# A bias product issued one pass later, and four small steps placed earlier in their engines' orders, in an attention and spectral-filter kernel

### Which function is being tuned?

```python
xg = x.reshape(b, GROUPS, c // GROUPS, h, w)
mu, var = xg.mean(axis=(2, 3, 4)), xg.var(axis=(2, 3, 4))
hn = ((xg - mu) * rsqrt(var + EPS)).reshape(b, c, h, w) * norm_w + norm_b
q, k, v = (conv1x1(hn, w_, b_).reshape(b, c, n) for w_, b_ in ((wq, bq), (wk, bk), (wv, bv)))
att = softmax(einsum('bci,bcj->bij', q, k) * c ** -0.5, axis=2)
out = einsum('bcj,bij->bci', v, att).reshape(b, c, h, w)
x = x + conv1x1(out, wp, bp)
```

### What was edited?

It has five parts. (1) `group_norm_bias` for image b is issued in pass b itself, at step 4 just ahead of `group_norm_mean(b + 1)`, where it was issued in pass b - 1 at step 6; for image 0 it moves from step 1 to step 4. On DVE `bias_of(b)` moves with it, to step 4 behind `row_sum(b, 4)`; `residual` now waits for `v_bv`, and `group_norm_c` waits until the product has read the old GB. (2) `out_project(p, 0)` loses its wait for `v_bv`, and `out_project(p, 1)` waits in its place for the third group-norm step of image b + 1 (GS read out of the bank). (3) `group_norm_b` moves ahead of `row_sum(b, 5)` on DVE, and `rstd` ahead of `scale(b, 5)` on POOL. (4) `out_hi(p, 0)` moves ahead of `exp(b, 1)` on ACT, and `out_lo(p, 0)` ahead of `row_sum(b, 1)` on DVE. (5) In the last pass PE's wait for `v_xl` at step 4 now stands too, where it was made only with a next image.

```diff
--- before.py
+++ after.py
@@ -475,14 +475,13 @@
 
                 pe.wait_ge(s["v_ol"], 2 * p + h + 1)
                 if h == 0:
-                    pe.wait_ge(s["v_bv"], p + 2 if nxt else B)
                     if is_later(p):
 
                         pe.wait_ge(s["a_ur"], p + 1)
                 else:
                     pe.wait_ge(s["v_xl"], 2 * p + 1)
                     if nxt:
-                        pe.wait_ge(s["v_bv"], p + 3)
+                        pe.wait_ge(s["v_gn"], 6 * p + 15)
                 d_ = slice(h * HALF, (h + 1) * HALF)
                 for n, (a, r) in enumerate(passes(WH[:, VI, :], WL[:, VI, :],
                                                   HNH[:, d_], HNL[:, d_])):
@@ -638,17 +637,18 @@
                         if t == 4:
                             values(p, 1, 2, pv=pv)
                     else:
-                        if t == 1:
-                            group_norm_bias(0)
                         if t == 3:
                             pe.wait_ge(s["d_mlp"], 16 * 4)
                             mm(bank(PV_BANK)[0:NF, W1S_AT:W1S_AT + HID],
                                MISC[0:NK, M_SEL:M_SEL + NF], W1[:], True, True)\
                                 .then_inc(s["p_w1s"], 1)
-                    if nxt and t == 4:
+                    if t == 4:
                         if prev:
                             pe.wait_ge(s["v_xl"], 2 * p + 1)
-                        group_norm_mean(b + 1, MISC_BANK)
+                        if cur:
+                            group_norm_bias(b)
+                        if nxt:
+                            group_norm_mean(b + 1, MISC_BANK)
                     if nxt and t == 5:
                         group_norm_variance(b + 1, MISC_BANK)
                     if prev and t == 5:
@@ -656,8 +656,6 @@
                             rt(0)
                         values(p, 1, 3, pv=pv)
                     if t == 6:
-                        if nxt:
-                            group_norm_bias(b + 1)
                         if prev:
                             out_project(p, 1, nxt)
                         if cur:
@@ -891,10 +889,9 @@
                         et_hi(b, t - 2)
                     if prev and t == 1:
                         et_hi(p, 7)
+                        out_hi(p, 0)
                     if cur:
                         exp(b, t)
-                    if prev and t == 1:
-                        out_hi(p, 0)
                     if t == 2 and not cur:
 
                         act.wait_ge(s["d_syn"], 32)
@@ -1016,6 +1013,7 @@
 
                 if is_later(n):
                     dve.wait_ge(s["v_gao"], n)
+                    dve.wait_ge(s["p_bv"], n)
                 dve.wait_ge(s["g_gn"], n + 1)
                 TS(GA[:], GD[:], VEC[:, 0:1], None, ALU.mult).then_inc(s["v_gn"], 1)
                 dve.wait_ge(s["v_gn"], 6 * n + 4)
@@ -1113,6 +1111,7 @@
             def residual(p, h):
 
                 dve.wait_ge(s["p_op"], 2 * p + h + 1)
+                dve.wait_ge(s["v_bv"], p + 1)
                 dve.wait_ge(s["g_x1"], 2 * p + 1)
                 STT(out=T[:, h * HALF:(h + 1) * HALF], in0=bank(MISC_BANK),
                     scalar=BV[:, bass.ds(p, 1)], in1=X[:, bass.ds(p * N + h * HALF, HALF)],
@@ -1196,27 +1195,28 @@
                     if nxt and t == 2:
                         dve.wait_ge(s["d_xs"], 16 * (B - 1))
                         stats(b + 1)
+                    if nxt and t == 5:
+                        group_norm_b(b + 1, MISC_BANK)
+                    if prev and t == 1:
+                        out_lo(p, 0)
                     if cur:
                         row_sum(b, t)
                     if nxt and t == 2:
                         stats_end()
+                    if cur and t == 4:
+                        if nxt:
+                            dve.wait_ge(s["p_gn1"], b + 2)
+                        bias_of(b)
                     if nxt and t == 4:
                         group_norm_a(b + 1, MISC_BANK)
-                    if nxt and t == 5:
-                        group_norm_b(b + 1, MISC_BANK)
-                    if prev and t == 1:
-                        out_lo(p, 0)
                     if prev and t == 5:
                         if not cur:
                             rt_lo(0)
                         out_lo(p, 1, pv)
                     if nxt and t == 6:
                         hn(b + 1)
-                        bias_of(b + 1)
                     if prev and t == 6:
                         residual(p, 1)
-                    if not prev and t == 2:
-                        bias_of(0)
                     if not prev and t == 3:
                         dve.wait_ge(s["p_w1s"], 1)
                         dve.tensor_copy(W1S[:], bank(PV_BANK)[0:NF, W1S_AT:W1S_AT + HID])\
@@ -1488,14 +1488,14 @@
                         hn_lo(b + 1)
                     if prev and t == 7:
                         keep_x1(p, 1)
+                    if nxt and t == 5:
+                        rstd(b + 1)
                     if cur:
                         scale(b, t)
                     if prev and t == 3:
                         keep_x1(p, 0)
                     if not cur and t == 3:
                         rst(0)
-                    if nxt and t == 5:
-                        rstd(b + 1)
 
             attention(image, pool)
```

### What did one profiled run look like?

How to read it: one execution, slowest core, us unless ns; L and a number is a source line. 1 busy time by engine, 2 the same in 40 slices (tenths; PEclk the granted TensorE clock), 3 DMA queues, 4 the chain that set the end, 5 groups by cost and what they waited for, 6 DMA issues and landing times.

```text
span 495.7 us, 7021 instructions
## 1 busy us (share of the span) xinstructions
PE 424.1 (86%) x2263; PEld 355.8 (72%) x2263; DVE 320.9 (65%) x575; ACT 255.1 (51%) x450; POOL 233.2 (47%) x169
## 2 busy tenths in 40 slices
PE   2687997999799889979997998899995339999996
PEld 2465875888587778758885877787874238888884
DVE  3576787648558854876485588548734553377774
ACT  1565665646455744655464557446652223245552
POOL 0476357336714761563367147516611242456753
PEclk9988998899899989988998999899999755599999
DMA  6900100100010010001000100100125000012122
GB/s 187 351 1 2 43 1 0 44 0 0 0 42 0 0 42 0 0 0 42 0 0 1 42 0 0 43 1 1 24 83 123 0 1 0 1 43 85 42 86 85
DMA packets 6094, 17.54 MB, mean 35 GB/s; under 512 B 1632, under 2 KB 2272, under 8 KB 5856
## 3 DMA queue, kind: packets, MB, share of 16 engines
q1 hardware_dynamic: 4784, 16.70, 9.8%
q10 hardware_dynamic: 1296, 0.66, 0.4%
HBM read 13.16 MB, written 4.19 MB: 35 GB/s over the span
## 4 chain that ended last, share of the span: by engine, by line
PE 67%; DVE 16%; ACT 8%; issue 5%; POOL 1%; DMA 1%; DVEq 0%; ACTq 0%
PE PS L386 52%; PE PS L450 6%; PE PS L505 6%; DVE NMX L1082 6%; ACT E L816 4%; DVE HNL L1109 2%; ACT HNH L794 2%; PE PS L496 1%; DVE ETL L1097 1%; DMA X<-in_x 1%; DVE K L1353 1%; PE PS L527 1%; DVE XTF L1056 1%; ACT ETH L825 1%; POOL E L1446 1%
## 5 line engine op out<-in xcount | busy, mean ns | idle before, releaser
L1446 POOL TENSOR_TENSOR E<-E,RI 128x1024 f32<-128x1024 f32 x64 | 124.6, 1947 | 157.4 <-DVE RI L1087 157.4
L1082 DVE TENSOR_REDUCE NMX<-PS 128x1 f32<-128x1024 f32 x64 | 78.1, 1220 | 59.0 <-PE PS L386 59.0
L825 ACT ACTIVATE ETH<-PS 128x512 fp32r<-128x512 f32 x128 | 69.6, 596 | 59.4 <-PE PS L450 59.0
L816 ACT ACTIVATE E<-PS,NMX 128x1024 f32<-128x1024 f32 x64 | 71.5, 1117 | 42.2 <-DVE NMX L1082 42.0
L1097 DVE TENSOR_TENSOR ETL<-PS,ETH 128x512 fp32r<-128x512 f32 x128 | 82.1, 683 | 8.4 <-ACT ETH L825 7.6
L450 PE MATMUL PS<-MISC,E 128*128 128x128 f32 x512 | 67.4, 275 | 2.1 <-POOL E L1446 2.1
L450 PEld LDWEIGHTS PS<-MISC,E 128*128 128x128 f32 x512 | 59.7, 142 | 12.4 <-POOL E L1446 3.4
L386 PE MATMUL PS<-ETH,VH 128*128 128x512 f32 x128 | 57.2, 447 | 4.8 <-DVE HNL L1109 4.5
L386 PE MATMUL PS<-ETH,VL 128*128 128x512 f32 x128 | 53.1, 415 | 0.0
L386 PE MATMUL PS<-ETL,VH 128*128 128x512 f32 x128 | 53.0, 414 | 0.0
L386 PE MATMUL PS<-KH,QH 128*128 128x512 f32 x128 | 43.7, 424 | 1.9 <-ACT E L816 1.1
(11 more groups left out here) (188 smaller groups left out, 797.5 us busy)
## 6 DMA issues: line engine op xcount, KB each, us to landing
XTF<-in_xt SPq DMA_DIRECT2D x8, 512.0 KB, 3.3
X<-in_x SPq DMA_DIRECT2D x7, 512.0 KB, 9.4
out<-X SPq DMA_DIRECT2D x7, 512.0 KB, 2.6
E<-in_gam SPq DMA_DIRECT2D x1, 1488.4 KB, 8.8
R<-in_ana SPq DMA_DIRECT2D x1, 1320.0 KB, 5.6
E<-in_syn SPq DMA_DIRECT2D x1, 752.0 KB, 4.3
X<-in_x ACTq DMA_DIRECT2D x1, 512.0 KB, 4.9
XTF<-in_syn SPq DMA_DIRECT2D x1, 512.0 KB, 5.2
```

Source lines behind the costliest of these rows:

```text
L816: act.activation(E[:, (t % 4) * N:(t % 4 + 1) * N], s_bank(t), ACT.Exp, bias=NMX[:, t % 2:t % 2 + 1], accum_out=RS[:, t % 4:t % 4 + 1]).th ...
L825: act.activation(et[:, h, 4 * k:4 * k + 4, i * P:(i + 1) * P], bank(ET_BANK + k).rearrange("p (j n) -> p j n", j=4), ACT.Copy).then_inc(s[ ...
L1082: dve.tensor_reduce(NMX[:, t % 2:t % 2 + 1], s_bank(t), AX.X, ALU.max, negate=True)\
L1446: TT(e, e, RI[:, t % 4:t % 4 + 1].broadcast_to([P, N]), ALU.mult)\
```

### How fast was the old version?

| | |
|---|---|
| median of 3 runs | 494.8 us (494.48 to 496.82) |
| the profiled execution | 497.48 us, of which its span is 495.7 us |
| PE matmuls busy | 424.1 us (86%) |
| DVE, ACT, POOL busy | 320.9 (65%), 255.1 (51%), 233.2 us (47%) |
| share of the chain that ended last | PE 67%, DVE 16%, ACT 8% |
| granted TensorE clock, mean | 0.921 of full speed |

### What did the forecast say?

PE was taken as bound by its waits for GB and BV and the half clock behind them. Gains of 31.8 (loop) + 2.8 (pass 0) + 0.6 (pass 7) - 0.2 (pass 8) = 35.0 from 497.48 gave 462.5 us, range 458 to 467.

### Did it help?

The edit saved 6.5% of the run time.

| | before | after |
|---|---|---|
| median | 494.84 us (4 runs, 494.48 to 496.82) | 462.91 us (4 runs, 462.83 to 463.13) |
| ratio, 95% interval | | 0.9348 [0.9323, 0.9373] |
| the profiled execution | 497.48 us, span 495.7 | 462.83 us, span 461.0 |

What follows compares the result with a forecast made beforehand.

Steps and rivals of the forecast that it cites:

- The two waits of step 6: PE's waits for GB (1.54 us) and BV (1.89 us) in step 6 go, 3.43 us per pass.
- The bias product: Moved from step 6 to step 4, it costs PE 0.12 us instead of 0.37 in each pass.
- The cause of the first wait is on POOL: In step 6, PE waits 1.54 us for GB because POOL's power starts only when a scaling has left the engine.
- The new wait at Q: At the Q projection PE waits for the next image's HNL, 1.1 us a pass, bounds 0 and 2.
- The evictions: In step 2 PE's wait for HNL goes: gain 0.62 us a pass, 0.4 as the low end.
- The clock: In the loop the clock stays up, saving 3.0 to 3.1 us in passes 1 and 4, 1.35 in four others.
- The rival with 474 us: The clock falls all the same, costing 1.7 us in each of six passes and pass 0; chance 0.11.
- Pass 0 and pass 7: Pass 0 gains 2.8 us as DVE's idle time for the power goes; pass 7 about 0.6 from step 2's wait.
- The end: In pass 8 PE gets a new wait for XTL, with 0.2 us lost.
- my nearest row: Pass 8 before: PE stood still for 2.8 us and kept full clock, used to take the loop's clock as staying up.
- XTF against a running POOL instruction: Rival: XTF waits for a running VL, up to 1.2 us in each of six passes, 470 us; chance 0.08.
- The slower rival: Short waits from T to Q keep the clock down, 20 us of each pass at half clock, 522 us; chance 0.03.

Runs made afterwards that it cites:

- Parts 1, 2 and 5 alone: The changed kernel with the power on POOL and the two first-half evictions back in their old places: 467.52 us, ratio 0.9393.
- the wait put back: The changed kernel with the second half's projection made to wait until XTF is written, a wait nothing needs: 490.2 us, ratio 0.9827.
- part 4 alone: The kernel before with only the two evictions of the first half moved up: 492.56 us, ratio 0.9829.
- the filled kernel: The kernel before with unused products on PE during its waits for GB and BV: 479.76 us, ratio 0.963.
- part 3 alone: The kernel before with only the power on POOL and GS on DVE moved up: 494.61 us, ratio 0.9919.
- products in the MLP's waits: The changed kernel with 22 and 18 unused products on PE ahead of its two long waits for the filter's MLP: 454.61 us, ratio 0.9159.
- all but part 3: The changed kernel with the power and GS back in their old places: 464.67 us, ratio 0.9348.
- the pass 8 experiment: The changed kernel without pass 8's wait for XTL and with the first half's residual ahead of the tables' low parts on DVE: 454.76 us, ratio 0.9122.

### Why was the prediction right, and where its terms were off?

The total was off by 0.4 us, and that is luck in part: the loop gained 1.9 us more than its term and the end lost 2.2 more. The choice of the base helped as well: between the profiled executions the gain was 34.7 us where 35.0 was forecast, but by the medians it was 31.9, and summed against the median of 494.8 the forecast would have been 459.8.

**The two waits of step 6 (3.43 us per pass)** went as written. Parts 1, 2 and 5 alone remove both, and the wait put back costs 4.54 us, close to what its idle time and its clock are worth (4.75). The margin that the prediction gave the second half's HNL was enough: no wait stands ahead of that projection.

**The bias product (+0.25)** is the term without support. Waits alone account for 0.62 + 3.43 - 0.44 = 3.61 of the 3.64 us per pass that are not clock, which leaves 0.03 for the product's change of place; with the 0.75 that part 4 alone measured it is -0.10. The price in the new place can be read from pass 7, which had no such product before: it took 30.03 us with parts 1, 2 and 5 alone and 29.82 before, so 0.21 where 0.12 was taken. That would leave a gain of 0.16 against the 0.37 of step 6; the loop does not show it.

**"The cause of the first wait is on POOL"** was wrong for the loop and right for pass 0. With the power moved up alone the wait lost 0.15 of 1.54 us in the loop, and half its length in pass 0. The prediction saw that POOL was late, and in its own part on the power it has DVE take GD behind a row maximum; it did not put the two together. In pass 4 that row maximum ended only 0.05 us after the power, so an earlier power could gain next to nothing. The mistake cost nothing in the sum, because the bias product left that chain altogether. In the sum the power is worth 2.8 us, all but 1 of it in pass 0.

**The new wait at Q** came where it was forecast, released by POOL's HNL, but 0.44 us instead of 1.1. HNL itself took 2.38 us as forecast, and the scaling ahead of it 2.38 beside XTF. The step that was mis-sized is the start of that chain: XTF was forecast for 219.34 against Q's forecast arrival at 223.35, that is 4.0 us ahead of it. After, XTF starts at 199.61 and PE arrives at 204.56 - 0.44 = 204.12, 4.5 us later: PE's own work from the end of the transposes of step 6 (196.86) to Q took 7.3 us where 6.9 was reckoned, and XTF came 2.75 us behind that end and not 2.89. From XTF to Q it is 4.95 us where the prediction laid 5.11 end to end. The 0.66 a pass that this saves are 4.0 us in the loop. Less the 1.3 that the bias product did not bring (6 x 0.22) and the 0.8 by which the clock was set too high, 1.9 are left, which is the loop's surplus.

**The evictions (0.62)** brought 0.75 per pass by themselves, 0.13 more than the wait that they remove; where the 0.13 come from is not shown.

**The clock** stayed at 1.00 in the loop, and its share was 11.8 us by the filled kernel, where the prediction's sum holds 31.8 - 6 x 3.2 = 12.6. That the clock depends on the idle time at this place is shown from both sides: filling the waits holds it up with everything else as before, and putting one wait back brings it down. The rival with 474 us did not come.

**Pass 0 and pass 7** gained 2.9 and 0.5 us, as forecast. For pass 0 the power alone is enough (35.92 to 32.75), but not all of it hangs on the power: without it pass 0 still gains 1.3 (34.58). Pass 7 gains the 0.75 of the evictions and pays 0.2 for the bias product, which the forecast had not counted there.

**The end (-0.2)** is the step that failed: the stretch behind the wait for `analysis` lost 2.4 us. The prediction took the clock there as unchanged. Two things make up the 2.4. The clock fell in pass 8: from T's transposes to the projection of the second half it is 6.76 us where it was 5.44, so 1.3. And the half clock ahead of the synthesis lasted 47.8 instead of 44.4 us; from PE's product with T behind the 49 small products (378.29 after, 414.08 before) to the end of the span it is 82.7 us instead of 81.6, so 1.1. The new wait for XTL, the 0.2 of the forecast, costs nothing here, since the products ahead of it ran at half clock and XTL was done first. The same stretch of pass 8 takes 7.01 us with that wait (parts 1, 2 and 5 alone) and 7.03 without (part 3 alone), with the same fall in both; where the clock stayed up, with the products in the MLP's waits, it takes 5.67, so there the 0.2 do show. The longer half clock is not tied to the new order either: it was 44.4 us in parts 1, 2 and 5 alone, which have that order.

The fall is where my nearest row failed. The prediction had used that very wait, 2.79 us in pass 8 of the kernel before, as its row for a clock that stays up. The same wait, 2.76 to 2.80 us, stands in nine profiles of this study. The clock stayed at 1.00 behind it in three: the kernel before, the same with filled waits, and the changed kernel with products in the MLP's waits. It fell in six: after, parts 1, 2 and 5 alone, part 3 alone, part 4 alone, all but part 3, and the wait put back. In before and after the 42 rows of PE in the 12 us ahead of it show the same products in the same order with nearly the same durations. The clock fell with the old order in pass 8 (part 3 alone, part 4 alone) and stayed up with the new one (products in the MLP's waits). So the fall is no effect of the new order in pass 8, and the row was one draw of an event that goes either way. The forecast for the loop leaned on this row and came out right without its help: what was left there, 0.44 us, is far from 2.8. What decides about the fall behind such a wait is open.

**XTF against a running POOL instruction** did not come, as VL ended 1.2 us ahead of it. The port rule of the Trainium skill, "SBUF — State Buffer", section "Who interferes with whom", is supported from the other side: POOL's scaling that began 0.17 us behind XTF again took 2.38 us, where scalings with no XTF beside them take 1.89, and in the pass 8 experiment a POOL copy took 2.04 us beside a DVE operation with two SBUF inputs and 0.61 us without. No run has an XTF that comes second. One DVE operation that did is the second low part in the pass 8 experiment: it began 0.45 us before POOL's copy ended and took 1.51 us for 1.22 in the kernel before.

**The slower rival** did not come either: nowhere in the passes did the clock stay away for longer than in the kernel before.

### What carries over to other kernels?

A small product that the next iteration needs, issued ahead of work on the path and sharing a PSUM bank with it, costs the idle time twice: here 3.6 us a pass of waiting and 2.0 us of clock behind it. Move such a product to where its operand is long there, and read the idle time of the engine that consumes a late result before calling the producer the cause. Where a wait can't go, unused products in it are a cheap way to measure the clock's share, and sometimes a gain in themselves; what two such cures save apart need not add (10.95 us together, 5.95 and 9.33 apart). A row of one execution in which the clock stayed up is no price for the next one.

### What did the runs show of the hardware beyond that?

That the clock falls behind a wait of a given length is no fixed matter: behind 2.76 to 2.80 us it fell in six profiles and stayed up in three, and in part 4 alone, behind waits of 1.54 and 1.89 us, it fell in five passes and stayed up in the sixth. How long the half clock at the end lasts is no fixed matter either: 30.7 to 47.8 us in nine profiles without products in the MLP's waits. And a POOL copy took 3.3 times as long (2.04 for 0.61 us) when DVE work with two SBUF inputs was moved beside it.
